# A token's gate row stored in its scattered row, in place of an indirect gather for each expert tile

**Profile.** The page is one execution under the profiler, slowest core; times in us unless marked ns, Lnnn a source line. Parts: engine busy times, 40 slices in busy tenths (PEclk is TensorE's granted clock), DMA queues, the critical chain, the costliest instruction groups (busy, mean ns, idle before and its releaser), DMA issues. The chain is left out here.

```text
span 489.4 us, 8770 instructions
## 1 busy us (share of the span) xinstructions
PE 426.4 (87%) x2160; PEld 284.8 (58%) x2161; DVE 298.3 (61%) x770; ACT 184.3 (38%) x346; POOL 285.5 (58%) x210
## 2 busy tenths in 40 slices
PE   2989999986999949995799868999999999999980
PEld 2345547553565426562366544877777777777760
DVE  4398657582577535784563733776777667766730
ACT  3252453251352415330111103445555455545520
POOL 3003621835256430656116575899989999999971
PEclk9998999998999979999699999999999999999995
DMA  7669951002010101002122564334344433444331
GB/s 244 187 218 376 373 197 45 1 2 89 0 43 0 56 33 43 0 0 89 44 67 51 115 158 86 64 71 75 65 73 79 75 66 65 82 72 74 55 55 21
DMA packets 32892, 42.91 MB, mean 88 GB/s; under 512 B 5244, under 2 KB 26116, under 8 KB 32744
## 3 DMA queue, kind: packets, MB, share of 16 engines
q1 hardware_dynamic: 21784, 27.81, 17.7%
q0 software_dynamic: 9024, 14.59, 16.4%
q10 hardware_dynamic: 2064, 0.28, 0.4%
HBM read 29.85 MB, written 12.81 MB: 87 GB/s over the span
## 5 line engine op out<-in xcount | busy, mean ns | idle before, releaser
L533 POOL TENSOR_TENSOR w_lo<-we,w_hi 128x1024 fp32r<-128x1024 f32 x30 | 88.1, 2938 | 3.2 <-ACT w_hi L706 3.2
L1500 PE MATMUL ps<-we,qx 128*128 x312 | 77.4, 391 | 7.8 <-issue 3.9
L545 POOL DMA_INDIRECT out_dram<-wg_s,meta x39 | 62.3, 1598 | 24.4 <-issue 11.1
L1500 PEld LDWEIGHTS ps<-we,qx 128*128 128x128 f32 x312 | 56.8, 190 | 30.3 <-issue 24.0
L691 ACT COPY qx<-ps 128x512 f32<-128x512 f32 x39 | 22.9, 587 | 121.0 <-PE ps L1492 106.3
L1330 PE MATMUL ps<-qx,kT 128*128 128x512 f32 x128 | 62.0, 606 | 4.5 <-DVE sm L912 4.1
L628 ACT ACTIVATE qx<-qT,hmask 128x128 f32<-128x128 f32 x128 | 39.2, 390 | 42.8 <-PE ps L1330 37.8
L912 DVE TENSOR_TENSOR sm<-ps,dmask 128x512 f32<-128x512 f32 x64 | 43.3, 688 | 12.1 <-PE ps L1330 10.9
L447 POOL TENSOR_TENSOR qx<-qT,hmask 128x1024 f32<-128x1024 f32 x16 | 30.4, 1897 | 29.9 <-ACT qT L609 15.2
L488 POOL DMA_INDIRECT routed<-h,idx x32 | 31.4, 981 | 25.9 <-issue 13.8
L437 POOL TENSOR_TENSOR rs<-ve,mhalf 128x4 f32<-128x4 f32 (+1 forms) x7 | 7.8, 1108 | 62.4 <-DVE ve L791 62.4
(11 more groups left out here) (211 smaller groups left out, 788.8 us busy)
## 6 DMA issues: line engine op xcount, KB each, us to landing
we<-in_ffn_w_kernel_dram SPq DMA_DIRECT2D x16, 512.0 KB, 10.5
we<-in_ffn_wo_kernel_dram SPq DMA_DIRECT2D x8, 512.0 KB, 10.5
wq_s<-routed SPq DMA_DIRECT2D x20, 133.0 KB
wk_s<-routed SPq DMA_DIRECT2D x19, 133.0 KB
xs<-in_attn_x_dram SPq DMA_DIRECT2D x4, 512.0 KB, 13.6
out_dram<-xs SPq DMA_DIRECT2D x4, 512.0 KB, 3.1
we<-in_wmod_dram SPq DMA_DIRECT2D x1, 1536.0 KB, 7.4
gsc<-gsc_dram SPq DMA_DIRECT2D x1, 1536.0 KB, 6.7
```

The lines of the kernel that those rows point to most:

```text
L533: g.tensor_tensor(w_lo[1], expert_up(e, 1), w_hi[1].bitcast(F32), ALU.subtract)\
L545: g.indirect_dma_start(out, bass.IndirectOffsetOnAxis(ap=meta[s % 4][:, TOK - D:TOK - D + 1].bitcast(I32), axis=0), ey[s % 2], None, compu ...
L1500: last = mm(down_ps, eit[s % 2][:, k, :], weights(e, 2 * FT * F + k * D, D), start=k == 0, stop=k == KF - 1)
```

**Starting point.**

- time, median of 3 runs: 480.45 us (478.79 to 483.38)
- span of the profiled execution: 489.4 us
- PE busy: 426.4 us, 87%
- POOL (GpSimd) busy: 285.5 us, 58%
- DVE (VectorE) busy: 298.3 us, 61%
- ACT (ScalarE) busy: 184.3 us, 38%
- 300 to 450 us: PE / POOL / DVE / ACT busy: 146.5 / 133.6 / 103.5 / 80.3 us of 150
- granted TensorE clock in 300 to 450 us: 1.00
- gather of gate rows (L527): x39, 39.3 us, mean 1009 ns
- add to the output (L545): x39, 62.3 us, mean 1598 ns
- rest of the second up weights (L533): x30, 88.1 us, mean 2938 ns

**Task.**

```python
x = L0_attn_x                                            # [4, 512, 256]
mod = (_silu(L0_c) @ L0_wmod).reshape(4, 6, 1, -1)
sa, ca, ga, sb, cb, gb = (mod[:, i] for i in range(6))   # one row of 256 for each batch
ga = (2 * (ga >= 0) - 1) * jnp.maximum(jnp.abs(ga), 0.25)
gb = (2 * (gb >= 0) - 1) * jnp.maximum(jnp.abs(gb), 0.25)
h = _layernorm(x) * (1 + ca) + sa
x = x + ga * retention(h, ...)                           # 16 heads, group norm, silu gate, out projection
h = _layernorm(x) * (1 + cb) + sb
# experts: top 2 of 8 by h @ gate_kernel, softmax weights "combine"
h0, h1 = h @ w0[e], h @ w1[e]
y = sum over e of combine[e] * ((_silu(h0) * h1) @ wo[e])
x = x + gb * y
```

**Modification.** A row in `routed` grows from 266 to 521 numbers: the batch number goes, and the gate row of the token's batch (256 numbers) is put behind the token number. SyncE fills these columns of the source tile `h2` by broadcast DMAs, four for each batch, and the scatters wait for them. The gather `fetch_gb` is gone with all its waits; the copy of a row's rest into `meta` takes 265 numbers in place of 10, and VectorE reads the gate row from there. The row loads, the scatters and the padding stores move 521 numbers for each row. The rows of modulation that GpSimd needs (`gsc`) lie in a ring of two batches, and the third and fourth are loaded when the first and second are done with; for that, the batch loops of SyncE and GpSimd are unrolled. The row buffers and the four `meta` buffers move into dead tensors.

```diff
-COMB, TOK, BAT, ROW = D, D + E, D + E + 1, D + E + 2
+COMB, TOK, GB, ROW = D, D + E, D + E + 1, D + E + 1 + D
 META = ROW - D
...
-        rows = [w[:, :, :].rearrange("p k n -> p (k n)")[:, 0:ROW] for w in (wq_s, wk_s)]
+        rowbuf = nc.alloc_sbuf_tensor_at("rowbuf", [P, 2, ROW], F32, offset=offset["wq_s"])
+        rows = [rowbuf[:, u, :] for u in range(2)]
...
-        gbr = [wv_s[:, u, :] for u in range(2)]
-        meta = [sb(f"meta{u}", [P, META]) for u in range(4)]
+        meta = [qd[:, :, :].rearrange("p k n -> p (k n)")[:, u * META:(u + 1) * META] for u in range(3)]
+        meta.append(wv_s[:, :, :].rearrange("p k n -> p (k n)")[:, FT * D - META:])
...
-            sp.dma_start(gsc[:, :, :].rearrange("p b n -> p (b n)"),
-                         gsc_dram.rearrange("b n -> (b n)").partition_broadcast(P)).then_inc(gsc_in, 16)
+            def load_gsc(b):
+                sp.dma_start(gsc[:, b % 2, :], gsc_dram[b].partition_broadcast(P)).then_inc(gsc_in[b % 2], 16)
+
+            load_gsc(0)
+            load_gsc(1)
...
-            with sp.Fori(0, B - 1) as b:
+            def fill_gb(b):
+
+                sp.wait_ge(h2_free, b + 1)
+                for t in range(NC):
+                    sp.dma_start(h2[:, t, GB:ROW], gb_dram[b].partition_broadcast(P)).then_inc(gb_rows, 16)
+
+            for b in range(B - 1):
+                fill_gb(b)
                 store_x(b, x2_out)
+                if b + 2 < B:
+                    sp.wait_ge(h2_ready, b + 1)
+                    load_gsc(b + 2)
...
                 load_rows(i, i)
+                if i == 1:
+                    fill_gb(B - 1)
                 if i == 2:
                     store_x(B - 1, x2_last)
                 if i == 7:
...
-                    settle(pool, [(idx_ready, b + 1), (row_ready, b + 1)], pool_passed)
+                    settle(pool, [(idx_ready, b + 1), (row_ready, b + 1), (gb_rows, 16 * NC * (b + 1))], pool_passed)
                 for t in tiles:
                     for k in range(TOPK):
                         g.indirect_dma_start(routed, bass.IndirectOffsetOnAxis(ap=idx[:, k, t:t + 1], axis=0),
...
-            with pool.Fori(0, B - 1) as b:
+            for b in range(B - 1):
...
-            def fetch_gb(i, s):
-
-                settle(pool, [(row_used, i + 3), (y_done, i + 1)], pool_passed)
-                g.indirect_dma_start(gbr[s % 2], None, gb_dram, bass.IndirectOffsetOnAxis(
-                    ap=meta[s % 4][:, BAT - D:BAT - D + 1].bitcast(I32), axis=0)).then_inc(gbr_in[s % 2], 16)
-
             def weights_lo(i, s):
                 e = pool.value_load(table(i)[0:1, 1, bass.ds(i, 1)], min_val=0, max_val=E - 1)
                 pool.wait_ge(w_hi_ready[1], i + (1 - EARLY))
                 g.tensor_tensor(w_lo[1], expert_up(e, 1), w_hi[1].bitcast(F32), ALU.subtract)\
                     .then_inc(w_lo_ready[1], 1)
 
-            def add_rows(i, s, first=False, last=False):
-
-
-                if not last:
-                    fetch_gb(i + 1, s + 1)
+            def add_rows(i, s, first=False):
+
...
                 if not first:
                     pool.wait_ge(added, 16 * i)
                     pool.sem_inc(added_ok, 1)
@@ -551,9 +554,7 @@
...
-            pool.wait_ge(gb_out, 16)
             pool.wait_ge(x2_out, 16 * (B - 1))
-            fetch_gb(0, 0)
...
             def weighted(i, s):
                 e = dve.value_load(table(i)[0:1, 1, bass.ds(i, 1)], min_val=0, max_val=E - 1)
                 dve.wait_ge(dn_full, i + 3)
-                wait(dve, gbr_value(i, s))
                 dve.wait_ge(added_ok, i + 3)
                 v.scalar_tensor_tensor(out=ey[s % 2], in0=down_ps,
-                                       scalar=meta[s % 4][:, bass.ds(e, 1)], in1=gbr[s % 2],
+                                       scalar=meta[s % 4][:, bass.ds(e, 1)], in1=meta[s % 4][:, GB - D:META],
                                        op0=ALU.mult, op1=ALU.mult).then_inc(y_done, 1)
```

More of the change, by code:

```diff
@@ L133, in adaln_block @@
         tokid = sb("tokid", [P, B * NC], I32)
-        batid = sb("batid", [P, B * NC], I32)
         saT, ca1T = sb("saT", [P, FT, B]), sb("ca1T", [P, FT, B])
-        gsc = sb("gsc", [P, B, 3 * D])
+        gsc = sb("gsc", [P, 2, 3 * D])
         dmask = sb("dmask", [P, H, P])
@@ L164, in adaln_block @@
         st1 = h2[:, 1, 0:B * NC * 6].rearrange("p (t k) -> p t k", k=6)
-        tmpl = z[:, 0, 0:ROW]
+        tmpl = z[:, :, :].rearrange("p k n -> p (k n)")[:, 0:ROW]
         spare = we[0:B, E - 2, :]
@@ L225, in sems @@
             return [sem(n) for n in names.split()]
-        c_in, wmod_in, small_in, w_in, wo_in, we_in, gsc_in = sems("c_in wmod_in small_in w_in wo_in we_in gsc_in")
+        c_in, wmod_in, small_in, w_in, wo_in, we_in, gb_rows = sems("c_in wmod_in small_in w_in wo_in we_in gb_rows")
+        gsc_in = sems("gsc_in0 gsc_in1")
         x_in = sems("x_in0 x_in1 x_in2 x_in3")
@@ L246, in adaln_block @@
             "pad_ready pad_early pad_out tls_ready table_pe tab_ready")
-        row_in, gbr_in = sems("row_in0 row_in1"), sems("gbr_in0 gbr_in1")
+        row_in = sems("row_in0 row_in1")
         rt_full, rt_dve, row_used, up0_full, up1_full, th_done, in_done, it_full, it_act, dn_full, y_done = sems(
@@ L251, in adaln_block @@
         rt_hi, w_hi_ready, w_lo_ready = sem("rt_hi"), sems("w0_hi_ready w1_hi_ready"), sems("w0_lo_ready w1_lo_ready")
-        SMALL, CONSTS = 16 * 10, 12
-        N_FRONT_CHAIN, N_TAIL_CHAIN = 4, 42
+        SMALL, CONSTS = 16 * 10, 11
+        N_FRONT_CHAIN, N_TAIL_CHAIN = 4, 41
         def row_loads(i, s):
@@ L259, in row_loads @@
             return loop_loads[0] + s // 2 + 1
-        def gbr_value(i, s):
-            return gbr_in[s % 2], 16 * row_loads(i, s)
         loop_loads = [None]
@@ L429, in _ @@
             g.iota(tokid[:, :], [[P, B * NC]], base=0, channel_multiplier=1).then_inc(const_ready, 1)
-            g.iota(batid[:, :].rearrange("p (b t) -> p b t", b=B), [[1, B], [0, NC]], base=0,
-                   channel_multiplier=0).then_inc(const_ready, 1)
             g.iota(ecol_i[:, :], [[0, 1]], base=0, channel_multiplier=1).then_inc(const_ready, 1)
@@ L459, in modulate @@
                 pool.wait_ge(h2n_ready, NC * b + NC)
-                g.tensor_tensor(hv, hv, gsc[:, bass.ds(b, 1), 2 * D:3 * D].broadcast_to([P, NC, D]),
+                g.tensor_tensor(hv, hv, gsc[:, b % 2:b % 2 + 1, 2 * D:3 * D].broadcast_to([P, NC, D]),
                                 ALU.mult).then_inc(h2m_ready, 1)
                 pool.wait_ge(h2m_ready, b + 1)
-                g.tensor_tensor(hv, hv, gsc[:, bass.ds(b, 1), D:2 * D].broadcast_to([P, NC, D]),
+                g.tensor_tensor(hv, hv, gsc[:, b % 2:b % 2 + 1, D:2 * D].broadcast_to([P, NC, D]),
                                 ALU.add).then_inc(h2_ready, 1)
@@ L469, in scale_wo @@
                     settle(pool, [(tail.full, tail.filled(b - 1, "wo23"))], pool_passed)
-                g.tensor_tensor(wob[:, :, :], wo_s[:, :, :], gsc[:, bass.ds(b, 1), 0:D].broadcast_to([P, FT, D]),
+                pool.wait_ge(gsc_in[b % 2], 16 * (b // 2 + 1))
+                g.tensor_tensor(wob[:, :, :], wo_s[:, :, :], gsc[:, b % 2:b % 2 + 1, 0:D].broadcast_to([P, FT, D]),
                                 ALU.mult).then_inc(wob_ready, 1)
             def add_bias(b):
-                bog = gsc[:, bass.ds(b, 1), 0:D]
+                bog = gsc[:, b % 2:b % 2 + 1, 0:D]
                 settle(pool, [(wob_ready, b + 1)], pool_passed)
@@ L503, in _ @@
             expand_q(0, 1)
-            pool.wait_ge(gsc_in, 16)
             pool.wait_ge(wo_in, 16 * 2)
@@ L573, in _ @@
             for i in range(EARLY + 4 * loops, N_TILES):
-                add_rows(i, i, last=i == N_TILES - 1)
+                add_rows(i, i)
         @block.scalar
@@ L767, in _ @@
             setup.inc(v.memset(carry[:, 0, :], 0.0))
-            setup.inc(v.memset(h2[:, :, COMB:ROW], 0.0))
+            setup.inc(v.memset(h2[:, :, COMB:GB], 0.0))
             dve.wait_ge(tanh_c, 1)
@@ L998, in choose_weights @@
                                      tokid[:, bass.ds(NC * b, NC)]))
-                tl.inc(v.tensor_copy(h2[:, :, BAT:BAT + 1].rearrange("p t a -> p (t a)").bitcast(I32),
-                                     batid[:, bass.ds(NC * b, NC)]))
                 dve.wait_ge(vt_ready, b + 1)
@@ L1064, in _ @@
             dve.sem_inc(tail.drained["dve"], 1)
-            dve.wait_ge(gsc_in, 16)
+            dve.wait_ge(gsc_in[0], 16)
             with dve.Fori(0, B - 1) as b:
```

**Estimate beforehand.** GpSimd was taken to set the tile loop's pace, with TensorE next at 5.16 us a tile. The sum was 480.45 - 10 (loop) - 1.3 (tail) - 2 (before the loop) + 1.5 (padding stores), about 469 us, range 463 to 477.

**After the run.** Change in run time: -1.5%.

The changed kernel took 472.46 us, median of 4 runs (468.83 to 475.39), beside 479.75 us for the kernel before (478.79 to 483.38): a ratio of 0.985, 95% interval 0.980 to 0.989. In a second comparison, of 5 rounds, it was 470.29 us against 478.90, ratio 0.981 (0.976 to 0.986). So it is 7 to 9 us faster. Medians here are of all runs, but ratios leave out the runs that fell into a slower state of the chip, so a kernel can show a larger median than its ratio tells.

The account below looks back on a forecast made before the run.

Parts of the forecast that it names:

- GpSimd is the limit of the loop: Tile loop: gather 1.01 us, gap 0.30, add 1.59, rest 2.43 past the add and gap 0.16 fill GpSimd's 5.50 us.
- TensorE takes over at 5.16 us a tile, a gain of 10 us: Tile loop: without gathers TensorE sets the pace at 5.16 us, giving back 0.34 us for each of about 29 tiles.
- this chain from TensorE through ScalarE to GpSimd's rest: Tile loop: TensorE, ScalarE's weight rounding and GpSimd's rest, nearly as long as 5.5 us, could keep the loop there.
- slower case: Padding stores take 11.7 us more, the next row load comes some 6 us late: 486 us; slower by over 1%, 0.05.
- Tail, 1.3 us: After the tile loop: one gather and its gap fall away once more, a gain of 1.3 us.
- Before the loop, 1 to 3 us won by fewer gathers and 1.5 us lost to padding stores of wider rows: Last batch's rows: four gathers fewer bring last scatter and tile 9 forward 1 to 3 us; padding stores charged 1.5 us.

**Why the prediction was right, and where its sum was off.**

The prediction was 469 us with a range of 463 to 477, and the kernel took 472.46 us (470.29 in a second comparison), 0.985 and 0.981 of the kernel before. The main cause of the gain is that the gather left GpSimd, which set the pace of the tile loop: from tile 10 to tile 38 the loop went from 154.03 to 148.04 us, 5.50 to 5.28 us a tile, and the tail behind it from 22.7 to 19.9 us. With the gather alone put back into the changed kernel the tiles took 5.50 us again, but for one, the tail 22.7 us, and the kernel 1.009 of the time of the kernel before. With the gathers alone taken out of the kernel before, it took 0.970 of its time.

That the number came out so near is in part luck. The sum of the terms was a gain of 11.8 us, and the traces show about 9: the loop was put 4 us too high and the tail 1.5 us too low.

**GpSimd is the limit of the loop: right.** Gather, gap, add, rest and gap filled the 5.50 us. The record of the rest starts while the add still runs, so its recorded 2.98 us hid that it needs 2.47 us. Reading from the end of the one to the end of the next gave the true sum. The chain of waits of the kernel before, which the prediction also called on, supports it less: between 380 and 420 us 76.3% of that chain is the landing of the adds and 6.6% the gather, and the rest is not in it. What shows the limit is that GpSimd's instructions stand back to back.

**TensorE takes over at 5.16 us a tile, a gain of 10 us: the floor is there, but it did not set the pace.** The term measured 6.0 us (154.03 to 148.04 us for 28 tiles). With GpSimd's rest halved in the changed kernel every tile took 5.15 us, so the floor exists. But in the changed kernel a ring over two tiles holds the mean at 5.28: TensorE's transposes of one tile, ScalarE's copy, tanh and two casts, GpSimd's rest, and then TensorE's down and up products up to the transposes two tiles on. In the changed kernel's trace it begins on TensorE with transposes (L1490):

```profile
401.04 0.60 PE L1490 MATMUL ps<-ident,dmask 128*128 128x128 f32 x4
...
402.62 0.62 PE L1482 MATMUL ps<-w_lo,rT_halves 128*128 128x512 f32 x2
403.08 1.90 PE L1498 MATMUL ps<-we,qx 128*128 x8
```

It goes on in ScalarE's timeline:

```profile
401.74 0.59 ACT L692 COPY qx<-ps 128x512 f32<-128x512 f32 x1 [2.45 <-PE ps L1490]
402.23 0.61 ACT L697 ACTIVATE sm<-ps 128x512 f32<-128x512 f32 x1
402.72 1.05 ACT L707 CAST w_halves<-we 128x1024 fp32r x1
403.67 1.05 ACT L707 CAST w_hi<-we 128x1024 fp32r x1
```

And it closes over GpSimd's rest, the weight load of the down product and the transposes of the tile after the next, in the timeline of all engines:

```profile
404.92 2.47 POOL L538 TENSOR_TENSOR w_lo<-we,w_hi 128x1024 fp32r<-128x1024 f32 x1 [0.43 <-ACT w_hi L707]
...
408.42 1.59 PEld L1498 LDWEIGHTS ps<-we,qx 128*128 128x128 f32 x8 [0.45 <-issue]
...
411.65 0.60 PE L1490 MATMUL ps<-ident,dmask 128*128 128x128 f32 x4
```

From 401.04 to 411.65 us are 10.61 us for two tiles. ScalarE works without a gap until 404.72, the rest ends at 407.39, and the weight loads of the down product begin 1.03 us later, after sitting idle for 0.45 us. In that 1.03 us TensorE has the last two up matmuls to run, and its queue holds register instructions that stand behind the wait for the rest: they begin at 407.4 us and end at 408.1, and the load of the expert's number is 0.31 us of them. In the tile before it is the same: the rest ends at 401.98 us, the register instructions begin at 402.0, and the weight loads follow at 402.99. The chain of waits of the changed kernel shows none of this: there it names little but matmuls.

The prediction named this chain from TensorE through ScalarE to GpSimd's rest as nearly as long as 5.5 us, but only for its slower case; it belonged in the sum.

**Tail, 1.3 us: right in kind, measured 2.8 us.** The term was one gather and its gap. From the start of tile 38 to the end it went from 22.7 to 19.9 us; all kernels with gathers have 22.7 or 22.8 us there, all without 19.1 to 19.9. The first of the last three adds comes 1.6 us earlier after that point, which is the term. The other part lies behind the start of the last add: from there to the end it is 9.0 us in the three traces with gathers and 7.6 to 7.8 us in the five without. What fills it was not tried.

**Before the loop, 1 to 3 us won by fewer gathers and 1.5 us lost to padding stores of wider rows: both right in kind, the loss too small.** Without gathers and with narrow rows the way from the last batch's first scatter to tile 10 shrinks from 35.3 or 35.6 us to 32.5 or 32.7. The wide rows take it back: 34.9 to 37.4 us in the three traces that have them and no gathers (the 37.4 at a granted clock of 0.91, the others at 0.95). The stores are one cause among several: GpSimd's adds between the scatters also waited longer for the add before to land, and in the changed kernel VectorE's rest took 3.35 us beside GpSimd's in place of 1.21, which cost 1.0 us of the 2.3 by which the two traces, with wide and with narrow rows, differ. Gain and loss together come to about nothing, as forecast: 35.3 us before, 35.2 and 34.9 us after. In time, the kernel without gathers, wide rows and what comes with them took 464.94 us where the changed kernel took 470.29, 5.35 us less; their profiled executions were only 2.45 us apart, so where the rest of the 5.35 us lies is open.

**The slower case, 486 us, by padding stores that take time by their bytes: did not come.** The eight stores took 10.09 us at 2084 bytes a row, where at 1064 bytes they took 11.73 us in the trace of the kernel before and 8.4 us in a kernel with narrow rows and no gathers. They do not go by their bytes. The row load behind them landed too late by 2 us, not by 6.

**What to carry to other kernels.**

When an engine that sets the pace of a loop is relieved, the next limit need not be the busiest engine: look for the longest ring of waits that closes over two or more turns, and add it up before taking the floor of one engine. Here that floor was 5.15 us and the ring held 5.28. A record that overlaps the one before it on the same engine is part waiting, so sum from end to end. Moving per-tile work into data that travels anyway removes instructions, but its bytes come due elsewhere: here the kernel without gathers won 14 us with narrow rows, and the wide rows and what comes with them took back about 5. The traces place 2.3 us of that just before the tile loop, where row loads, scatters and stores of double width follow each other.

**What the runs showed of the hardware.**

An indirect scatter of 128 rows took GpSimd 981 ns both at 1064 and at 2084 bytes a row, a gather of 1 KB rows 1009 ns, and the accumulating add of such rows 1.55 to 1.60 us. Eight stores of 128 rows in SyncE's queue took 10.1 us at 2084 bytes a row and 8.4 to 11.7 us at 1064. VectorE's copy of 265 numbers for each of 128 partitions took 0.29 us where the copy of 10 took 0.16. With a register load in TensorE's queue behind a semaphore wait, the weight loads of the next product began 1.0 us after the awaited result; with the rest halved, the tiles ran at 5.15 us with that load in place. VectorE's rest of the first up weights took 1.21 to 1.23 us alone and 3.35 us where it started 0.1 us after GpSimd's rest of the second, ending 1.1 us after it.
